# The first token group of a transformer block worked in token halves, its loads split over two queues

## The diff under test

- x lies in memory as group, partition, tile, channel. The first group is loaded as two halves of two tiles, one on SyncE's queue and one on ScalarE's; the scale's weights follow on SyncE's queue and the shift's on ScalarE's. The mask and the scale's weights are issued ahead of the vectors.
- The first group's squares, powers, clamps and norms, its transposes, scaling, shifting, hi and lo parts and the K product are done by halves of 256 tokens, each with both channel chunks in one instruction. The scale's products stand ahead of the first half's transposes, the shift's ahead of the second half's.
- The second mask table and its copy move behind the first scores. V of tiles 2 and 3 moves to the place of four dummies, behind the third scores; its copies follow the first exponentials on ScalarE. Two stretches of three dummies become one of two and one of three.
- The clearing of v_diag (v_m) goes from VectorE to GpSimd.

Left out of the diff are renamed semaphores and the counts of waits.

```diff
--- before.py
+++ after.py
...
@@ -236,6 +238,10 @@
             return ps_c[:, c, :] if is0(g) else ps_a[:, c, :]
+        def first_xt(h):
+            return ps_a[:, 2 - 2 * h:4 - 2 * h, 0:GTOK // 2]
@@ -258,12 +264,12 @@
                 if is0(g):
-                    sp.dma_start(x1[:], x_v[0]).then_inc(x_first_loaded, 16)
+                    sp.dma_start(x1[:, 0:2], x[0][:, 0:2]).then_inc(x_first_loaded[0], 16)
                     return
                 if g > 1:
                     sp.wait_ge(x_normed, TILES * g - TILES // 2)
                     sp.wait_ge(x_biased, TILES * g)
-                sp.dma_start(x_in[:], x_v[g]).then_inc(x_loaded, 16)
+                sp.dma_start(x_in[:], x[g]).then_inc(x_loaded, 16)
@@ -277,8 +283,9 @@
             load_x(0)
+            sp.dma_start(mask_raw[row_tile(0), :], mask).then_inc(mask_first_loaded, 16)
+            sp.dma_start(mod_sb[:, 0], mod_w[:, 0]).then_inc(mod_loaded, 16)
             sp.dma_start(vec[:], vecs).then_inc(vec_loaded, 16)
-            sp.dma_start(mask_raw[row_tile(0), :], mask).then_inc(mask_first_loaded, 16)
             load_w(0)
@@ -323,16 +330,34 @@
-            def modulation():
+            def modulation(s):
                 pe.wait_ge(cond_silu, 1)
-                pe.wait_ge(mod_loaded, 16)
-                for s in range(2):
-                    for m in range(CK):
-                        for k in range(CK):
-                            last = pe.matmul(ps_m[:, s, m * BATCH:(m + 1) * BATCH],
-                                             mod_sb[:, s, k, m * P:(m + 1) * P], cond[:, k, :],
-                                             start=(k == 0), stop=(k == CK - 1))
-                    last.then_inc(mod_done, 1)
+                pe.wait_ge((mod_loaded, shift_w_loaded)[s], 16)
+                for m in range(CK):
+                    for k in range(CK):
+                        last = pe.matmul(ps_m[:, s, m * BATCH:(m + 1) * BATCH],
+                                         mod_sb[:, s, k, m * P:(m + 1) * P], cond[:, k, :],
+                                         start=(k == 0), stop=(k == CK - 1))
+                last.then_inc(mod_done, 1)
+            def first_x_transposed(h):
+                for t in (2 * h, 2 * h + 1):
+                    if h == 0:
+                        pe.wait_ge(x_first_normed, t + 1)
+                    else:
+                        pe.wait_ge(x_normed, t - 1)
+                    for c in range(CK):
+                        last = pe.transpose(first_xt(h)[:, c, (t % 2) * P:(t % 2 + 1) * P],
+                                            x_nrm[:, t, c * P:(c + 1) * P], ident[:])
+                last.then_inc(xt_done, 1)
+            def first_k_proj(h):
+                pe.wait_ge(h1_lo_done, h + 1)
+                half = slice(h * GTOK // 2, (h + 1) * GTOK // 2)
+                for c in range(CK):
+                    last = product(k_bank(0, c)[:, half], wk, h1, slice(c * P, (c + 1) * P), half, CK)
+                    if h == 1:
+                        last.then_inc(k_done, 1)
@@ -349,6 +374,9 @@
                 pe.wait_ge(mask_step, 4)
+                if i == 1:
+                    pe.wait_ge(q_copied, 4)
+                    pe.wait_ge(q_second_copied, 4)
                 for k in range(NT // 2):
@@ -359,16 +387,13 @@
                 if bank is ps_m:
-                    pe.wait_ge(v_copied, TILES)
+                    pe.wait_ge(v_copied, TILES // 2)
                     pe.wait_ge(exp_tab_ready, 1)
-                elif not is0(g):
+                else:
                     pe.wait_ge(pt_first, TILES * (g - 1))
                     pe.wait_ge(pt_second, TILES * (g - 1))
                 for t in range(TILES):
-                    if is0(g) and t < TILES // 2:
-                        pe.wait_ge(x_first_normed, t + 1)
-                    else:
-                        pe.wait_ge(x_normed, TILES * g + t + 1 - TILES // 2)
+                    pe.wait_ge(x_normed, TILES * g + t + 1 - TILES // 2)
                     for c in range(CK):
@@ -388,7 +413,7 @@
                 if is0(g):
-                    pe.wait_ge(mask_tab_copied, 2)
+                    pe.wait_ge(mask_tab_copied, 1)
                 if g == 1:
...
@@ -437,8 +462,7 @@
                 if n == 0:
-                    pe.wait_ge(q_copied, 4)
-                    pe.wait_ge(q_second_copied, 4)
+                    pe.wait_ge(mask_tab_copied, 2)
                 elif n == 2:
...
@@ -677,15 +701,14 @@
                 first_scores(0)
-                v_proj(0, (2, 3))
+                mask_table(1)
                 first_scores(1)
                 max_transposed(0)
                 x_transposed(1, ps_m)
                 scores_t(0)
                 max_transposed(1)
                 first_scores(2)
-                pe.wait_ge(maxt_copied, 2)
-                keep_warm(4)
+                v_proj(0, (2, 3))
                 scores_t(1)
@@ -734,14 +757,16 @@
             keep_warm(10)
-            modulation()
-            x_transposed(0)
-            keep_warm(3, ps_a[:, 3, 0:P])
+            modulation(0)
+            first_x_transposed(0)
+            modulation(1)
+            first_x_transposed(1)
+            keep_warm(2)
             mask_table(0)
-            keep_warm(3, ps_a[:, 3, 0:P])
-            mask_table(1)
+            keep_warm(3)
             pe.wait_ge(wk_lo_done, 1)
-            k_proj(0)
+            first_k_proj(0)
+            first_k_proj(1)
             wait_w_lo(pe, 0)
@@ -762,7 +787,8 @@
             act.dma_start(cond[:], cond_t).then_inc(cond_loaded, 16)
-            act.dma_start(mod_sb, mod_w).then_inc(mod_loaded, 16)
+            act.dma_start(x1[:, 2:4], x[0][:, 2:4]).then_inc(x_first_loaded[1], 16)
+            act.dma_start(mod_sb[:, 1], mod_w[:, 1]).then_inc(shift_w_loaded, 16)
             act.wait_ge(consts_ready, 1)
@@ -780,16 +806,18 @@
-                wait_x(act, g)
                 if not is0(g):
+                    wait_x(act, g)
                     act.wait_ge(xt_done, CK * g)
-                    act.wait_ge(x_inverted, g)
+                    act.wait_ge(x_inverted, g + 1)
                 for t in tiles:
+                    if is0(g):
+                        act.wait_ge(x_first_loaded[t // 2], 16)
                     act.activation(x_nrm[:, t, :], x_src(g)[:, t, :], ACT.Square, scale=1.0 / 16.0,
                                    accum_out=x_ssq[:, t:t + 1]).then_inc(x_squared, 1)
             def x_norms(g, tiles=range(TILES)):
-                act.wait_ge(x_inverted, g + 1)
+                act.wait_ge(x_inverted, g + 2)
                 act.wait_ge(x_squared, TILES * g + TILES)
@@ -805,11 +833,18 @@
             def h1_parts(g):
-                if not is0(g):
-                    act.wait_ge(v_done, TILES * g)
+                act.wait_ge(v_done, TILES * g)
                 for c in range(CK):
                     act.wait_ge(h1_full, CK * g + c + 1)
                     act.activation(h1_hi[:, c, :], h_full[:, c, :], ACT.Copy).then_inc(h1_hi_done, 1)
+            def first_h1_parts():
+                for h in range(2):
+                    half = slice(h * GTOK // 2, (h + 1) * GTOK // 2)
+                    act.wait_ge(h1_full, h + 1)
+                    act.activation(h1_hi[:, :, half], h_full[:, :, half], ACT.Copy).then_inc(h1_hi_done, 1)
+                    if h == 0:
+                        qk_split_hi(1)
...
@@ -961,6 +996,7 @@
                 first_exps(0)
+                first_v_copy((2, 3))
                 h1_parts(1)
@@ -1003,18 +1039,17 @@
             x_squares(0)
-            qk_split_hi(0)
             x_norms(0, (2, 3))
             modulation_shift()
-            qk_split_hi(1)
+            qk_split_hi(0)
+            first_h1_parts()
             w_split_hi(1)
-            h1_parts(0)
             x_squares(1)
             w_split_hi(2)
             first_q_copy()
             x_norms(1)
             w_split_hi(3)
-            first_v_copy()
+            first_v_copy((0, 1))
             first_group()
@@ -1037,13 +1072,19 @@
                                pattern=[[-1, P]], channel_multiplier=1).then_inc(ident_ready, 1)
+            pool.memset(v_m[:], 0.0).then_inc(v_zeroed, 1)
             def x_power(g):
-                if not is0(g):
-                    pool.wait_ge(x_inverted, g)
+                pool.wait_ge(x_inverted, g + 1)
                 pool.wait_ge(x_squared, TILES * g + TILES)
                 pool.tensor_tensor(x_pow[:], x_ssq[:], neg_half[:], ALU.pow).then_inc(x_powed, 1)
+            def first_x_power(h):
+                pool.wait_ge(x_squared, 2 * h + 2)
+                pool.tensor_tensor(x_pow[:, 2 * h:2 * h + 2], x_ssq[:, 2 * h:2 * h + 2], neg_half[:, 2 * h:2 * h + 2], ALU.pow)\
+                    .then_inc(x_powed, 1)
@@ -1139,14 +1180,15 @@
             pool.wait_ge(consts_ready, 1)
-            x_power(0)
+            first_x_power(0)
+            first_x_power(1)
             pool.wait_ge(mod_step, 2 * CK + 2)
```

(70 more changed lines are left out.)

## What the kernel has to compute

```python
def _adaln(x, c, norm_w, scale_w, scale_b, shift_w, shift_b):
    sc = jax.nn.silu(c)
    shift = sc @ shift_w.T + shift_b
    scale = jnp.clip(sc @ scale_w.T + scale_b + 1.0, 0.1, 10.0)
    norm = jnp.maximum(jnp.linalg.norm(x, axis=-1, keepdims=True) * x.shape[-1] ** (-0.5), EPS)
    h = x / norm * norm_w
    return h * scale[:, None, :] + shift[:, None, :]

def _attention(x, attention_mask, qkv_w, proj_w, proj_b):   # 16 heads of 16
    ...
    attn = jnp.einsum('bhnd,bhmd->bhnm', q, k) * HEAD_DIM ** (-0.5)
    mask = attention_mask[:, None, None, :]
    attn = jnp.where(mask == 0, -jnp.inf, attn)
    all_inf = jnp.all(attn == -jnp.inf, axis=-1, keepdims=True)
    attn = jnp.where(all_inf, 0.0, attn)
    p = jax.nn.softmax(attn, axis=-1)
    out = jnp.einsum('bhnm,bhmd->bhnd', p, v).transpose(0, 2, 1, 3).reshape(B, N, C)
    return out @ proj_w.T + proj_b

def _mlp(x, w1, b1, w2, b2):                                # 256 -> 2 x 1024 -> 256
    h = x @ w1.T + b1
    x1, x2 = jnp.split(h, 2, axis=-1)
    return jax.nn.silu(x1) * x2 @ w2.T + b2
x = x + _attention(_adaln(x, c, ...), attention_mask, qkv_w, proj_w, proj_b)
x = x + _mlp(_adaln(x, c, ...), mlp_w1, mlp_b1, mlp_w2, mlp_b2)
```

## Where the time went without the edit

| | |
|---|---|
| time, median of 3 runs | 267.35 us (262.94 to 269.01) |
| the profiled execution's own time / its span | 264.57 us / 262.8 us |
| PE busy | 256.2 us (97%) |
| DVE busy | 186.6 us (71%) |
| ACT busy | 155.0 us (59%) |
| POOL busy | 98.4 us (37%) |
| mean granted TensorE clock, share of full | 0.994 |
| share of the chain that ended last: PE / DVE / ACT | 90% / 4% / 3% |

### One profiled run, no edit

One profiled execution on the slowest core, in us unless ns is written; L12 is line 12 of the kernel. 1 busy time (PEld: TensorE's weight loads), 2 busy tenths in 40 slices (PEclk: granted clock), 3 DMA queues, 4 the chain that ended last, 5 costly groups with the idle time before them and its releaser, 6 DMA issues.

```text
span 262.8 us, 7071 instructions
## 1 busy us (share of the span) xinstructions
PE 256.2 (97%) x2980; PEld 217.3 (83%) x2980; DVE 186.6 (71%) x295; ACT 155.0 (59%) x314; POOL 98.4 (37%) x95
## 2 busy tenths in 40 slices
PE   7999899999999999999999999999999999999996
PEld 7979787887787879897878889897878889988895
DVE  5765877499889867546989786546988776266653
ACT  5637584658679673654588774654586753155440
POOL 1384376607565534124077415024065521130000
PEclk9979999999999999999999999999999999999999
DMA  6953200000200000003000001000000000100002
GB/s 224 364 146 120 84 4 5 2 2 0 82 2 1 2 0 17 28 22 100 2 2 0 2 0 39 4 22 21 4 2 0 2 0 22 60 0 2 0 0 80
DMA packets 6798, 9.69 MB, mean 37 GB/s; under 512 B 1008, under 2 KB 5360, under 8 KB 6768
## 3 DMA queue, kind: packets, MB, share of 16 engines
q1 hardware_dynamic: 6480, 8.70, 10.1%
q10 hardware_dynamic: 288, 0.56, 0.6%
HBM read 7.15 MB, written 2.10 MB: 35 GB/s over the span
## 4 chain that ended last, share of the span: by engine, by line
PE 90%; DVE 4%; ACT 3%; issue 1%; POOL 1%; DVEq 0%; POOLq 0%; ACTq 0%
PE ps_m L316 31%; PE ps_m L619 13%; PE ps_a L316 10%; PE ps_c L316 5%; PE ps_c L566 4%; PE ps_a L529 4%; PE ps_a L511 3%; PE ps_c L543 3%; PE ps_a L619 2%; PE ps_c L619 2%; PE ps_c L324 2%; PE ps_c L552 2%; PE ps_a L431 1%; PE ps_a L373 1%; PE ps_c L491 1%
## 5 line engine op out<-in xcount | busy, mean ns | idle before, releaser
L316 PE MATMUL ps_m<-h_hi,w_hi 128*128 128x512 f32 x116 | 49.7, 428 | 0.0
L316 PE MATMUL ps_m<-h_lo,w_hi 128*128 128x512 f32 x116 | 45.6, 393 | 0.0
L316 PE MATMUL ps_m<-h_hi,w_lo 128*128 128x512 f32 x116 | 45.5, 392 | 0.0
L930 ACT ACTIVATE g_hi<-gate 128x512 fp32r<-128x512 f32 x32 | 20.3, 636 | 36.5 <-DVE gate L1425 36.5
L1058 POOL TENSOR_TENSOR s_sb<-s_sb,s_max 128x1024 f32<-128x1024 f32 x12 | 23.5, 1955 | 28.8 <-DVE s_max L1376 28.8
L1417 DVE SCALAR_TENSOR_TENSOR gate<-ps_m,vec,gate 128x512 f32<-128x512 f32 x28 | 20.9, 747 | 13.0 <-PE ps_m L316 11.7
L1080 POOL TENSOR_TENSOR g_lo<-gate,g_hi 128x512 fp32r<-128x512 f32 x11 | 14.2, 1295 | 39.8 <-ACT g_hi L930 39.8
L619 PE MATMUL ps_m<-w_hi,g_hi 128*128 128x256 f32 x96 | 27.8, 289 | 0.0
L619 PE MATMUL ps_m<-w_lo,g_hi 128*128 128x256 f32 x96 | 27.0, 281 | 0.0
L619 PE MATMUL ps_m<-w_hi,g_lo 128*128 128x256 f32 x96 | 27.0, 281 | 0.0
L316 PEld LDWEIGHTS ps_m<-h_hi,w_hi 128*128 128x128 f32 x116 | 21.8, 188 | 5.7 <-issue 0.6
(11 more groups left out here) (188 smaller groups left out, 622.9 us busy)
## 6 DMA issues: line engine op xcount, KB each, us to landing
out<-y SPq DMA_DIRECT2D x16, 128.0 KB, 1.7
x_in<-x SPq DMA_DIRECT2D x3, 512.0 KB, 3.9
gate<-weights SPq DMA_DIRECT2D x2, 512.0 KB, 6.0
y<-weights SPq DMA_DIRECT2D x2, 512.0 KB, 5.2
w_raw<-weights SPq DMA_DIRECT2D x2, 512.0 KB, 3.8
w_raw<-weights SPq DMA_DIRECT2D x3, 256.0 KB, 5.5
x<-x SPq DMA_DIRECT2D x1, 512.0 KB, 4.1
s_sb<-mod_w ACTq DMA_DIRECT2D x1, 512.0 KB, 4.9
```

Source lines behind the costliest of these rows:

```text
L316: last = pe.matmul(dst, lhs[a][:, k, lhs_at], rhs[b][:, k, rhs_at], start=(k == 0 and (a, b) == PARTS[0]), stop=(k == n - 1 and (a, b) == ...
L930: act.activation(g_hi[:, j, :], gate[:, j % 2, :], ACT.Copy).then_inc(g_hi_done, 1)
```

## On the chip

Slower: a run takes 2.2% more time than it did.

| | before | changed |
|---|---|---|
| time, median of 4 executions each | 265.65 us (262.94 to 269.01) | 271.0 us (267.71 to 272.69) |
| ratio to the kernel before, 95% interval | | 1.022 (1.0173 to 1.0267) |
| the profiled execution's own time / its span | 264.57 / 262.8 us | 272.69 / 270.9 us |
| PE busy | 256.2 us (97%) | 262.6 us (97%) |
| mean granted clock in the record | 0.994 | 0.981 |

Measured once more beside other kernels, the changed kernel took 268.75 us (266.49 to 269.7), ratio 1.0192 (1.0155 to 1.023).

A forecast was written before the change was run, and what follows sets the result against it. The prediction took the chain to the first K product as the bound where the change acts, afterwards TensorE (97% busy). Savings of 0.8 + 1.8 + 0.0 = 2.6 us from 267.35 us led to 264.5 us, range 260.5 to 267.8 us.

The forecast's parts named there:

- VectorE's passes over the second half end at about 13.0 us, which saves 0.8 us: First group's scaling and shifting: second half ready near 13.0 instead of 13.73 us, after losing about 0.8 us to ScalarE waits.
- Half of K already lies behind by then, which saves 1.8 us: First group's K product, about 4.56 us whole: half its columns done when the second half is ready, saving 1.4 to 2.2 us.
- Scaling starts at about 8.2 us instead of 9.87: VectorE's first scaling pass: starts earlier because the modulation's critical part is halved, itself saving some 0.7 us.
- V's new place costs nothing (0.4 us gained, 0.4 us lost): First group: late V tiles fill 1.80 us of dummies and idle time, gaining 0.4 us; copies between exponentials lose about 0.4.
- The sum: Whole kernel: 0.8 + 1.8 + 0.0 = 2.6 us saved, or 1% of 267.35 us.
- The way to slower: First group: half-clock stretch (3.50 us) lengthens over Q and V, 4 us of extra products, 269 us; over 2% slower: 0.04.

## Afterwards

### Why the prediction was wrong

Forecast were 264.5 us and a saving of 1%; the kernel took 271.0 us, 2.2% more, above the range.

**The main cause** is TensorE's clock in the first 50 us: the changed kernel runs at 1.2 GHz for longer. In the trace before there are 3.4 us of such time behind the modulation (13.9 to 17.3 us); the changed kernel has 13.4 us (7.3 to 20.7 us) in its first trace and 10.0 us (8.9 to 18.9 us) in its second. With four more dummies at the start and nothing else, the first V product came at 19.08 us, against 24.11 and 22.44 us in the changed kernel and 20.99 us in the kernel before. The first trace, of the longest execution, has another 10.2 us later in the first group: the work from the fourth scores to the second group's K product took 11.6 us (41.05 to 52.63 us) at half clock there and 8.3 us (38.09 to 46.41 us) at full clock in the second trace.

How often this happens decides the time. The kernel before took less than 265 us in 20 of 32 executions, the changed kernel never less than 266.4 us in eight. Its second trace, of 266.5 us, explains a loss of 1.9 us of span; the three other executions measured with it took 268.6 to 269.7 us, and that their rest is clock too is likely, not shown.

The loads bring the wait: with them the scale's weights landed at 7.1 us instead of 6.1 and TensorE stood idle for 1.1 to 1.3 us. The loads alone made the kernel before 1.3% slower (ratio 1.0014 to 1.0246), putting the old ones back took 1.2% off the changed one. In every trace in which TensorE waited 0.9 us or more for those weights (five), its clock was at half by 9.4 us. The Trainium skill, "TensorE: Matmul & The Clock Gate", section "HAM oscillation — how this bites in real kernels", describes a kernel whose clock falls in waits for DMA of about 3 to 5 us. These five traces agree in kind, after waits of only 0.97 to 1.34 us. But two traces with no wait at all, both with the work by halves, stayed at half too, to about 17.5 us, so the wait is a cause and not the only one.

Step by step:

- *VectorE's passes over the second half end at about 13.0 us, which saves 0.8 us.* This did not come even at full clock: with the halves alone, where the scaling started at 8.53 us, the second half was ready at 13.82 us, against 13.73 us for the whole group before. Its last three passes waited for each other and for ScalarE.
- *Half of K already lies behind by then, which saves 1.8 us.* The overlap was right: with the halves alone K started 1.2 us earlier, the first V product came 2.6 us earlier and the kernel was 0.6% faster (0.9937). But 1.4 of the 2.6 us are the full clock in K and Q, which the kernel before lacked in its trace. In the changed kernel the 24 half-size K products took 4.69 us, most at half clock, and started at 16.49 us.
- *Scaling starts at about 8.2 us instead of 9.87.* **This is the step that failed first.** It took the landing of the weights and the clock after it as given, though the diff changes the loads and TensorE's work. In the changed kernel the weights landed at 7.12 us and scaling started at 10.16 us (9.21 us in the second trace); shift, h_hi and h_lo waited for half-rate modulation products behind it.
- *V's new place costs nothing (0.4 us gained, 0.4 us lost).* At full clock the piece from the first V product to the second group's K product took 23.97 us in the changed kernel and 23.60 us before, so the estimate was 0.4 us off. V's new place alone cost 1.1% (1.0024 to 1.0202), more than that; the one trace of it has 0.5 us of this at the start and 0.2 us in that piece. Of seven traces with V late, four have a half-clock stretch that starts in the first group's attention (at 22.2, 24.3, 27.9 and 41.3 us, for 3.4 to 14 us); of four with V in its old place none has. That the missing dense products do it is not shown: with such products put into the gap the trace had no such stretch, but the median stayed where it was.
- *The sum.* 267.35 less 2.6 us is 264.75 us, not 264.5; that changes nothing.
- *The way to slower: fewer dummies and a gap between the halves of K lengthen the half-clock stretch over Q and V, for 269 us.* The longer stretch came, at 268.75 to 271.0 us, but elsewhere: it began in the modulation and ended within K, there was no gap between K's halves, Q and V ran at full clock in both traces, and it came behind late weights, which this way does not name. That the number is so near is luck. It was given a chance of 0.04, though the half-clock stretch stood in the rows and the change put 1 MB of loads on another schedule.

Open: how the 2% divide. Halves 0.994, loads 1.013 and V's place 1.011 multiply to 1.018, near the 1.019 to 1.022 of all three, but loads and halves with V in its old place had a median of 267.7 us and a shortest execution of 262.9 us, so the parts seem to act through one clock rather than to add. Open too is the standstill of 1.25 and 1.55 us within the probabilities-times-V products, in two of eleven traces, both with V late and halves; the trace names no releaser.

### What to carry to other kernels

Before moving loads or dummies at a kernel's start, ask when TensorE's next input lands, and whether TensorE stays busy until then; here loads whose weights came 1.1 us later made the kernel 1.3% slower, and four more dummies took the changed kernel's median from 268.75 to 267.18 us. Test the parts of such a change alone: the work by halves was a gain of 0.6% that the loads and V's new place buried. Read one trace as one execution: two of the same kernel differed by 6 us here. Place dummies to last until the load in its latest landing, at the full clock, not until its usual one.

### What was not expected

- Ten dummies last 4.6 us if the clock rises behind them and as little as 3.9 us if it rises within them, so the execution whose clock rises sooner runs out of work sooner: with V's new place alone and the loads of before, TensorE waited 0.97 us for weights that landed at 6.2 us.
- A record of granted clock of 1.00 can stand over 12 us of products spaced for 1.2 GHz (0.21 us for 256 columns).
- With an 8 KB load issued behind instead of ahead of the 256 KB of weights, these landed at 5.7 us in one execution, against 6.6 to 7.2 us in the five traces with the other order.
